# Two other PSUM banks near the end, and a new order of calls and dummy products on every engine

### Which function is being tuned?

```python
x = x + attn(layernorm(x), Wq, Wk, Wv, Wo)           # 16 heads of 16
x = x + xattn(layernorm(x), ctx, mask, Wq, ...)      # softmax(energy, axis=1): over the heads
h = layernorm(x)
gate = einsum(q4(h, s_in), q4(gate_w)); up = einsum(q4(h, s_in), q4(up_w))
x = x + einsum(q4(silu(gate) * up, s_in_down), q4(down_w))
# q4: amax of 16 -> e4m3 scale -> nearest of 0, .5, 1, 1.5, 2, 3, 4, 6 -> times the scale
```

### What does the change do?

`inputs_T(1)`, the transpose of the second sequence's rounded input, goes to bank HO in place of M, and `hidden_T(1)`, the transpose of a hidden half, to W0 in place of M. All five lists of calls but that of the DMA queue are put in a new order, and the dummies have new counts, places and banks (those ahead of the first real product go from 108 to 64). The call for a piece of work does the same as before. The core of the diff (each part is one engine's list):

```diff
# GpSimd
                 weight_product(1)
-                weight_product(2)
                 weight_units(4)
                 normalise(0)
+                weight_shifted(3)
                 normalise(1)
-                weight_shifted(3)
                 normalise(2)
                 normalise(3)
+                weight_product(2)
                 normalise(4)
                 normalise(5)
-                weight_units(5)
                 weight_product(3)
                 normalise(6)
+                weight_units(5)
# VectorE
                 weight_scales(0, 1)
+                weight_amax(1)
                 self_outputs(0)
-                weight_amax(1)
                 weight_amax(2)
...
                 queries()
+                weight_clipped(1)
                 weight_shifted(2)
-                weight_clipped(1)
                 key_max(0)
...
                 hidden(2)
-                weight_clipped(5)
+                hidden(3)
                 hidden_amax(2)
-                hidden(3)
                 hidden_amax(3)
                 hidden_scales(1)
+                weight_clipped(5)
                 hidden_units(2)
# ScalarE
-                    act.copy(..., M.bitcast(BF16)[:, 0:NE * TOK]).then_inc(s["xT"], 1)
+                    act.copy(..., (M, HO)[b].bitcast(BF16)[:, 0:NE * TOK]).then_inc(s["xT"], 1)
...
-                    ps = (M, M, HO, W0)[n]
+                    ps = (M, W0, HO, W0)[n]
...
                 keys(0)
+                self_exp(0, 1)
                 keys(1)
-                self_exp(0, 1)
                 self_exp(1, 0)
+                self_exp(1, 1)
+                weight_magnitude(0)
                 self_inverse(0)
-                self_exp(1, 1)
                 self_inverse(1)
-                weight_magnitude(0)
...
+                input_magnitude(1)
                 hidden_T(0)
-                input_magnitude(1)
-                hidden_T(1)
                 inputs_T(1)
                 gated(2)
                 gated(3)
                 weight_copy(4)
+                hidden_T(1)
# TensorE
                 pe.wait_ge(s["still"], 1)
-                keep_warm(22, w1)
-                keep_warm(24, ho)
+                keep_warm(16, w1)
+                keep_warm(2, ho)
                 keep_warm(6, w0)
-                keep_warm(2, w1)
-                keep_warm(54, w1)
+                keep_warm(10, mid)
+                keep_warm(30, mid)
+                constants()
                 self_inputs()
-                constants()
+                keep_warm(18, w1)
                 self_projection(0, w0.take("a_qz", 1), s["a_q_ps"])
                 self_projection(1, w1.take("a_kT", 1), s["a_k_ps"])
                 score_rows(0, 0)
                 score_rows(0, 1)
+                keep_warm(12, w1)
                 self_value()
                 weight_row(0, 1)
                 score_rows(1, 0)
-                keep_warm(10, mid)
                 score_rows(1, 1)
...
+                keep_warm(10, w1)
+                keep_warm(30, w1)
                 inputs_T(1)
+                weight_T(4)
                 gate_up(2)
                 gate_up(3)
                 keep_warm(22, ho)
                 keep_warm(16, ho)
+                keep_warm(6, mid)
+                keep_warm(50, mid)
+                keep_warm(14, w0)
+                hidden_T(1)
+                keep_warm(36, ho)
+                keep_warm(8, mid)
+                weight_T(5)
+                keep_warm(36, ho)
                 down(0)
-                keep_warm(26, w0)
                 hidden_T(2)
                 hidden_T(3)
                 down(1)
```

More of the change, by code:

```diff
@@ L624, in _ @@
                 weight_scales(0, 1)
+                weight_amax(1)
                 self_outputs(0)
-                weight_amax(1)
                 weight_amax(2)
                 self_outputs(1)
+                masks()
                 weight_shifted(0)
                 variance(1, 0)
-                masks()
                 weight_rounded(0)
                 weight_clipped(0)
+                cross_inputs(0)
                 weight_top(1, 2)
-                cross_inputs(0)
                 weight_scales(1, 2)
@@ L650, in _ @@
                 head_sum(2)
+                head_sum(3)
                 key_max(4)
-                head_sum(3)
                 key_max(5)
+                key_max(6)
                 head_sum(4)
-                key_max(6)
                 weight_clipped(3)
+                head_sum(5)
                 key_max(7)
-                head_sum(5)
+                weight_shifted(4)
                 head_sum(6)
@@ L662, in _ @@
                 key_max(9)
-                weight_shifted(4)
+                variance(2, 0)
                 head_sum(8)
-                variance(2, 0)
                 key_max(10)
@@ L700, in _ @@
                 hidden_shifted(2)
+                hidden_rounded(2)
                 hidden_shifted(3)
-                hidden_rounded(2)
+                hidden_clipped(2)
                 hidden_rounded(3)
-                hidden_clipped(2)
+                hidden_clipped(3)
                 hidden_product(2)
-                hidden_clipped(3)
                 hidden_product(3)
@@ L840, in inputs_T @@
                     act.wait_ge(s["xT_ps"], b + 1)
-                    act.copy(xT[:, b].rearrange("p c t -> p (c t)"), M.bitcast(BF16)[:, 0:NE * TOK]).then_inc(s["xT"], 1)
+                    act.copy(xT[:, b].rearrange("p c t -> p (c t)"), (M, HO)[b].bitcast(BF16)[:, 0:NE * TOK]).then_inc(s["xT"], 1)
                 def gated(n):
@@ L868, in _ @@
                 self_queries()
+                maxima(0)
                 self_values()
-                maxima(0)
                 self_exp(0, 0)
@@ L873, in _ @@
                 keys(0)
+                self_exp(0, 1)
                 keys(1)
-                self_exp(0, 1)
                 self_exp(1, 0)
+                self_exp(1, 1)
+                weight_magnitude(0)
                 self_inverse(0)
-                self_exp(1, 1)
                 self_inverse(1)
-                weight_magnitude(0)
                 values(0)
                 values(1)
+                residual(1, 0)
                 weight_magnitude(1)
-                residual(1, 0)
                 keys(2)
                 values(2)
+                inputs(0)
+                weight_copy(0)
                 weight_shifts(1)
-                weight_copy(0)
-                inputs(0)
                 residual(1, 1)
@@ L892, in _ @@
                 queries(0)
+                keys(3)
+                inputs(1)
                 exp(0)
-                inputs(1)
+                exp(1)
                 weight_magnitude(3)
                 inverse(0)
-                exp(1)
                 weight_shifts(3)
@@ L900, in _ @@
                 exp(3)
+                queries(1)
                 inverse(1)
-                keys(3)
-                queries(1)
+                exp(4)
                 inverse(2)
-                exp(4)
+                inverse(3)
                 exp(5)
-                inverse(3)
+                exp(6)
                 weight_copy(1)
-                exp(6)
                 inverse(4)
+                inverse(5)
                 weight_magnitude(4)
-                inverse(5)
                 exp(7)
+                inverse(6)
                 outputs(0)
-                inverse(6)
                 exp(8)
                 inverse(7)
+                weight_copy(2)
+                exp(9)
                 weight_magnitude(5)
-                exp(9)
+                residual(2, 0)
                 inverse(8)
-                residual(2, 0)
-                weight_copy(2)
                 exp(10)
+                exp(11)
                 input_magnitude(0)
-                exp(11)
                 weight_copy(3)
+                values(3)
                 inputs_T(0)
-                values(3)
                 gated(0)
@@ L1224, in inputs_T @@
                     pe.wait_ge(s["x_q"], b + 1)
-                    ps = mid.take("xT", b + 1).bitcast(BF16)
+                    ps = (mid, ho)[b].take("xT", b + 1).bitcast(BF16)
                     for c in range(NE):
@@ L1248, in hidden_T @@
                         pe.wait_ge(s["qh_d"], n - 1)
-                    ps = (mid, mid, ho, w0)[n].take("hT", n + 1).bitcast(BF16)
+                    ps = (mid, w0, ho, w0)[n].take("hT", n + 1).bitcast(BF16)
                     for j in range(FH // P):
@@ L1286, in _ @@
                 maxima(1)
+                score_columns(1, 0)
                 key(1)
-                score_columns(1, 0)
+                score_columns(1, 1)
                 self_heads(0)
-                score_columns(1, 1)
-                keep_warm(10, w0)
+                self_carry(0)
                 self_heads(1)
-                self_carry(0)
                 value(0)
@@ L1299, in _ @@
                 weight_row(1, 2)
-                keep_warm(10, w0)
```

(66 more changed lines are left out.)

### Where does the old version spend its time?

How to read it: one execution, slowest core, us unless ns; L and a number is a source line. 1 busy time by engine, 2 the same in 40 slices (tenths; PEclk the granted TensorE clock), 3 DMA queues, 4 the chain that set the end, 5 groups by cost and what they waited for, 6 DMA issues and landing times.

```text
span 132.8 us, 3058 instructions; the slowest of 8 cores (131.9 to 132.8 us)
## 1 busy us (share of the span) xinstructions
PE 109.4 (82%) x1250; PEld 84.0 (63%) x1250; DVE 101.5 (76%) x206; ACT 64.3 (48%) x117; POOL 75.6 (57%) x72
## 2 busy tenths in 40 slices
PE   6999799989996998988969999996667329676981
PEld 6998676557774985736735567595435129556970
DVE  6834899619974967978598989999979599069971
ACT  3001471854568074089884936835561562260630
POOL 6590000299273099567999999990595730983000
PEclk9999999999999999999999999999999955999999
DMA  4899999400000000000000000000000000000002
GB/s 116 165 309 366 298 247 335 158 6 5 0 0 0 5 0 2 0 0 7 0 0 0 0 5 0 0 5 0 0 0 5 0 2 0 0 5 0 0 5 69
DMA packets 2412, 7.02 MB, mean 53 GB/s; under 512 B 268, under 2 KB 492, under 8 KB 2014
## 3 DMA queue, kind: packets, MB, share of 16 engines
q1 hardware_dynamic: 2386, 6.81, 17.0%
q10 hardware_dynamic: 12, 0.02, 0.2%
HBM read 6.59 MB, written 0.23 MB: 51 GB/s over the span
## 4 chain that ended last, share of the span: by engine, by line
POOL 34%; PE 31%; DVE 16%; issue 12%; ACT 5%; POOLq 0%; DVEq 0%
POOL pr L280 15%; PE W L974 6%; POOL w_t L255 6%; POOL q_w L260 5%; PE W L1133 3%; POOL w_r L269 3%; POOL w_t L267 3%; DVE w_t L436 2%; PE M L1119 2%; PE HO L974 2%; PE M L1261 2%; POOL ctxT L293 2%; PE W L1014 1%; DVE a_qzb L478 1%; ACT aw L857 1%
## 5 line engine op out<-in xcount | busy, mean ns | idle before, releaser
L974 PE MATMUL W<-still 128*128 128x128 bf16 x326 | 24.1, 238 | 1.3 <-DVE still L341 1.1
L255 POOL TENSOR_TENSOR w_t<-raw_w,w_inv 128x1024 f32<-128x1024 f32 x6 | 11.6, 1934 | 22.9 <-DVE w_inv L430 21.2
L974 PEld LDWEIGHTS W<-still 128*128 128x128 bf16 x326 | 22.4, 109 | 2.9 <-DVE still L341 1.1
L280 POOL TENSOR_TENSOR pr<-ex_room,rden 125x896 f32<-125x896 f32 x12 | 21.6, 1842 | 0.0
L260 POOL TENSOR_TENSOR q_w<-w_r,w_sc 128x1024 bf16<-128x1024 bf16 x6 | 11.5, 1911 | 7.2 <-DVE w_r L453 7.2
L512 DVE TENSOR_REDUCE negmax<-scores 125x56 bf16<-125x896 f32 x12 | 13.0, 1086 | 2.9 <-PE scores L1174 2.7
L822 ACT ACTIVATE ex_room<-scores 125x896 f32<-125x896 f32 x12 | 10.9, 909 | 7.6 <-PE scores L1183 7.6
L518 DVE TENSOR_REDUCE den<-ex_room 125x56 f32<-125x896 f32 x12 | 12.7, 1069 | 1.2 <-ACT ex_room L822 1.2
L1174 PE MATMUL scores<-qz,kT 64*125 64x224 f32 x96 | 12.3, 375 | 0.0
L974 PE MATMUL HO<-still 128*128 128x128 bf16 x152 | 10.9, 234 | 0.0
L1174 PEld LDWEIGHTS scores<-qz,kT 64*125 64x125 f32 x96 | 8.1, 183 | 4.0 <-issue 4.0
(11 more groups left out here) (223 smaller groups left out, 232.1 us busy)
## 6 DMA issues: line engine op xcount, KB each, us to landing
raw_w<-ffn_w SPq DMA_DIRECT2D x3, 1024.0 KB, 11.4
aw<-a_w SPq DMA_DIRECT2D x4, 256.0 KB, 6.1
cw<-c_w SPq DMA_DIRECT2D x4, 256.0 KB, 12.3
ctxT<-ctx_t SPq DMA_DIRECT2D x2, 375.0 KB, 11.5
mask<-mask_t SPq DMA_DIRECT2D x1, 328.1 KB
xs<-x SPq DMA_DIRECT2D x1, 224.0 KB, 3.4
out<-xn SPq DMA_DIRECT2D x2, 112.0 KB, 1.9
w_t<-bias_cols ACTq DMA_DIRECT2D x1, 4.0 KB
```

The source lines that it names most:

```text
L255: pool.tensor_tensor(blocks(w_t[:, i % 2]), blocks(piece(raw_w, i)), spread(piece_blocks(w_inv, i), WC // BLK), ALU.mult).then_inc(s["w_t" ...
L280: pool.tensor_tensor(pr[:, kc, :, q].rearrange("p h t -> p t h"), ex[:, i % 4], rden[:, i].unsqueeze(2).to_broadcast([KP, HALF, H]), ALU.m ...
L974: pe.matmul(ps[:, 0:P], still[:], still[:], start=True, stop=True, skip_group_check=True)
```

### How long did it take before?

| what | value |
|---|---|
| median of 3 runs | 134.79 us |
| the profiled execution, its time and its span | 134.49 us, span 132.8 us |
| granted TensorE clock, mean of each core | 0.955 to 0.974 |
| busy: PE, PEld, DVE, ACT, POOL | 82%, 63%, 76%, 48%, 57% |
| chain that ended last, by engine | POOL 34%, PE 31%, DVE 16%, issue 12%, ACT 5% |
| dummy products on W (326 of them) and on HO (152) | 24.1 and 10.9 us of PE |

### What was expected?

The kernel was taken as bound by the order in which four call lists meet, not one engine. Gains of 1.55, 1.0 and 2.2 us (4.75), less 1 us for the middle, left 3.75: 131.0 us, range 128.6 to 133.6.

### What happened to the run time?

New time over old: 0.9899, so faster.

The changed kernel took 133.81 us (median of 20 runs) beside 134.77 us for the kernel before (20 runs): a ratio of 0.9899, 95% interval 0.9871 to 0.9926, so 1.0% less.

A forecast was written before the change was run, and what follows sets the result against it.

The forecast's parts named there:

- The start: Kernel start: 44 fewer dummies ahead of the first transpose let it start 1.55 us sooner.
- The exponential and the dummies in self-attention: Self-attention: exponential ahead of the second key copy, ten dummies taken from between two score products; 1.0 us gained.
- The middle: Reordered GpSimd and VectorE: no gain; a product behind the normalisations and a clip VectorE waits for may cost 1 us.
- The two banks: Near the end: second input's transpose, with its own bank and place, starts 2.4 us sooner; 2.2 us counted after dummies.
- The clock: Dummies placed otherwise, a sixth of TensorE's chain time at half clock adds 7 us (138 us); slower by over 1%: 0.07.

### Why was the prediction wrong?

I forecast 131.0 us, 3.75 us less; the ratio of 0.9899 is 1.4 us less. The direction was right, the size was not.

The main cause of the measured gain is that the second input's transpose no longer waits for its bank and the transpose ahead of it. With the old banks and order put back and the clock kept, a core's median span went from 130.15 to 132.0 us and the time to 1.0048 of that before, where it had been 0.9928. The rest of the change, a gain at the front and a loss near the end, came out at about nothing: that 132.0 us, with TensorE's idle stretches filled as well, stands beside 132.2 us for the kernel before.

The main cause of the shortfall is that the forecast was summed on one core and the time is set by the slowest of eight: the traced core (core 4, the slowest of the profiled execution before) went from 132.8 to 129.7 us, 3.1 us less, while the slowest core of a run went from a median of 132.7 us (48 runs of the kernel before) to 131.3 us (12 of the changed one), 1.4 us less. That the sum came as near as 0.65 us on the traced core was in part luck: there a collision cost 1.7 us and self-attention gave 0.6 us less than counted, and a loss of 1 us that I had put down for the middle did not come.

- **The start, 1.55 us.** I held that fewer dummies ahead of the first transposes would let everything behind them come sooner. On the core I read this was right and more: first transposes 1.52 us sooner, first scores 1.86 us. As a gain of the time it is the step that failed: with the new start alone in the old kernel the time was 0.9994 of that before. The median span fell by 0.8 us, that of the slowest core not at all (132.6 and 132.65 us). Another core of the same execution of the kernel before had its transposes at 8.55 us already. With the sooner start some cores then waited up to 1.0 us for the first feed-forward weight to land. And the gain hangs on the clock: core spans with a mean clock of 0.97 or more fell by 1.1 us, the others by 0.4 us, and in each of the six compared runs the slowest core was one of the others. In the trace these are the cores that lost their clock once more, between 91 and 99 us.
- **The exponential and the dummies in self-attention, 1.0 us.** Mis-sized: between the first scores and the transposed weight maxima the traced core gained 2.25 - 1.86 = 0.39 us. I counted the ten dummies taken out (0.66 us) and overlooked the twelve put in ahead of the value product, which are on the chain that ended last with 0.78 us.
- **The middle, a loss of 1 us.** Mis-sized: the shift was 2.25 us when the weight maxima were transposed and 2.23 us when the last normalised weights ended. On balance the new order there cost nothing.
- **The two banks, 2.2 us.** The 2.4 us at the transpose came as forecast (4.64 - 2.23 = 2.41). What reached the end on the traced core was 0.8 us. I named the 36 dummies right ahead of the first down product as what might take part of it back, and counted 0.2 us; they stood in every run. It was mostly a collision I had not looked for: the clip of the last weight piece moved behind the scales, so GpSimd's product of it ran beside VectorE's two hidden units, which took 3.00 us in place of 1.29 us. With that product cut to an eighth they took 1.48 us; with the product whole and another 36 dummies, those behind the second hidden transpose, away, they still took 3.00 us. The Trainium skill, in "SBUF — State Buffer", section "SBUF: two separate sides", says that GpSimd and VectorE share one pair of ports as a lock for a whole instruction, and that a VectorE operation with two inputs in SBUF contends for it with a GpSimd operation that reads SBUF. By that rule a unit, whose two inputs lie in SBUF, stands until the product is done, and the trace agrees: the slower of the two took 2.40 us and ended 0.56 us behind the product, the other, which had started ahead of it, 0.68 us.
- **The clock.** I named it only as a way to be slower, at 138 us. It cost less, but in most runs: in the compared runs of the changed kernel half of all core spans had a mean clock of 0.99 or less, with a median of 130.9 us beside 129.8 us for the others, and in each of the 12 runs the slowest core was one of them. Filling three idle stretches left 4 of 56 such spans, but each of the four set its run's time, at 132.5 us or more, and the time was 0.9928 of that before; on the one that was traced the weight had landed late. In the three runs in which no core fell the slowest span was still 130.8 to 131.2 us, so the clock is the smaller part of the shortfall. The loss of clock that the kernel before has at 106 to 113 us is gone in the changed one, and the shift beside it stayed at 2.2 us until the second input was ready: it had cost nothing there.
- **The first weight.** I had no term for its landing. In the traced execution of the changed kernel, on the four cores with a mean clock of 0.996 or more, VectorE's first pass over it started at 13.51, 13.79, 13.97 and 14.18 us, and they ended at 129.7, 129.9, 130.1 and 130.3 us. With three stretches filled, a core that started it at 14.64 us ended at 130.8 us with a clock of 1.00. The two move together, but no run changed when the weight lands, so this is not shown to be the cause.

What stays open is why of cores with the same idle stretch some fall and some do not, and how much of the time hangs on the landing of the first weight alone: neither its place in the queue nor its size was changed in a run. The new banks and the new order of the two transposes were only put back together, so their shares are open too.

### What carries over to other kernels?

A time set by the slowest of eight cores is forecast from all eight traces: look whether a gain at the front exists on every core and what each core would wait for next, here a transfer. When a call between two engines is moved, look at what it sets off on the other engine and which operations that will run beside; a product of 1.9 us is harmless beside maxima and costs 1.7 us beside a two-input multiplication. An idle stretch of TensorE that is on no path can still cost, since the clock may fall behind it; here filling two and then three of them did not shorten the time, as some core fell behind another.

### What did the runs show of the hardware?

The granted clock fell from 2.4 to 1.2 GHz (1.00 to 0.50 in the rows) 1 to 2 us behind idle stretches of only 0.88 us, on three of eight cores, while the others with the same stretch kept it. Three stretches of core 6, which fell, and then of core 4, which did not, in one execution of the changed kernel (us; busy share and count of PE, PEld, DVE, ACT and POOL; granted clock, DMA share, GB/s):

```profile
22.00:23.00 1.00, 0.16 (x4) 0.00 (x1) 0.90 (x4) 1.00 (x3) 0.00 (x0) 1.00 0.97 340
...
24.00:25.00 1.00, 1.00 (x6) 0.59 (x3) 1.00 (x1) 0.28 (x1) 1.00 (x1) 0.67 0.95 268
25.00:26.00 1.00, 1.00 (x3) 0.42 (x2) 0.96 (x2) 0.00 (x0) 1.00 (x2) 0.50 0.79 204
```

```profile
22.00:23.00 1.00, 0.15 (x4) 0.00 (x0) 0.90 (x4) 1.00 (x3) 0.00 (x0) 1.00 0.99 376
...
24.00:25.00 1.00, 1.00 (x5) 0.64 (x4) 1.00 (x1) 0.26 (x1) 1.00 (x1) 1.00 0.83 222
25.00:26.00 1.00, 1.00 (x8) 0.44 (x7) 0.97 (x2) 0.32 (x1) 1.00 (x2) 1.00 0.68 205
```

A VectorE operation with a single input of 64 elements per partition stood just as long beside GpSimd's product (1.84 us in place of 0.20 us), while maxima of 512 elements (0.68 us) ran beside it at their usual length.

In the kernel before, cores of one execution ran the same dummies at different rates: up to 4 us cores 0 and 4 both ran 10 to 12 in each us, but from 5 to 6 us core 0 ran 22 and core 4 only 12, with a granted clock of 1.00 in the rows of both. Why is open.
